# Segment sums of two edge blocks in one visit of TensorE

## The diff under test

The loop on TensorE goes over two blocks at a time: `M1`, `M2`, `M1`, then both `AGG`, then `M2`. Each of the two `AGG` has a PSUM bank of its own: odd blocks the old one, even blocks a bank that only the prologue used. Both register loads stand ahead of the second `M1`, and one branch, on the sum of both counts of further windows, stands behind the first quarter of the second `M2`. On VectorE both `ADD` stand behind `E_LO` of every second visit, with one branch after them; the register loads of the first block stand ahead of `TR`, those of the second behind it.

```diff
-        psA = bank("psA", [P, PIECES, FQ])
+        psA = [psT[1][:, 0:PIECES * FQ].rearrange("p (c f) -> p c f", c=PIECES), bank("psA", [P, PIECES, FQ])]
...
+                    if j == 0 and after_one is not None:
+                        after_one()
...
-            def AGG(b, par, first=False, sets=J):
-                more = pe.value_load(win_row[0:1, bass.ds(4 * b + 1, 1)], min_val=0, max_val=NW - 1)
-                before = pe.snap(extra, min_val=0, max_val=BLOCKS * NW)
+            def AGG(b, par, before=None, sets=J):
                 pe.wait_ge(mlo_done, 2 * b + 2)
                 pe.wait_ge(sel_done, b + 1)
-                if not first:
-                    pe.wait_ge(added, b)
+                if before is not None:
+                    pe.wait_ge(added, b - 1)
                     pe.wait_ge(addedx, before + 1)
                 sum_window(par, sel[par], sets).then_inc(agg_done, 1)
...
             with pe.Fori(0, LOOP) as i:
-                for u in range(2):
-                    b = 2 * i + 3 + u
-                    M1(b, 1 - u, "e")
-                    state = AGG(b - 2, 1 - u)
-                    M2(b - 1, u, "e")
-                    AGGX(b - 2, 1 - u, state)
+                b = 2 * i + 3
+                M1(b, 1, "e")
+                M2(b - 1, 0, "e")
+                more_1, more_0, before = further(b - 2), further(b - 1), so_far()
+                pe.reg_add(any_more, more_1, more_0)
+                pair_more = pe.snap(any_more, min_val=0, max_val=2 * NW)
+                M1(b + 1, 0, "e")
+                AGG(b - 2, 1, before)
+                AGG(b - 1, 0, before)
+                def rest():
+                    with pe.If(pair_more > 0):
+                        AGGX(b - 2, 1, more_1)
+                        AGGX(b - 1, 0, more_0)
+                M2(b, 1, "e", after_one=rest)
...
             def iteration(b, half, u):
+                if u == 0:
+                    w_1 = windows(b - 3)
                 TR(b + 1, half + u, 1 - u)
-                w = windows(b - 2)
+                if u == 0:
+                    w_0 = windows(b - 2)
                 HID_LO(b, u)
-                ADD(b - 2, w)
                 E_LO(b + 1, 1 - u)
+                if u == 0:
+                    ADD(b - 3, 1, w_1)
+                    ADD(b - 2, 0, w_0)
+                    dve.reg_add(any_more, w_1[1], w_0[1])
+                    with dve.If(dve.snap(any_more, min_val=0, max_val=2 * NW) > 0):
+                        ADDX(b - 3, 1, w_1)
+                        ADDX(b - 2, 0, w_0)
                 SEL(b - 1, 1 - u)
                 MSG(b - 1, half - 1 + u, 1 - u)
-                ADDX(b - 2, w)
```

More of the change, by code:

```diff
@@ L127, in gnn_program @@
         part_q = sb("part_q", [P, 1])
-        summed = sb("summed", [P, FQ])
+        summed = [sb(f"summed{i}", [P, FQ]) for i in range(2)]
         ident = sb("ident", [P, P])
@@ L434, in M1, with M2 @@
                     last.then_inc(m1_done, 1)
-            def M2(b, par, kind, first=False, sets=J):
+            def M2(b, par, kind, first=False, sets=J, after_one=None):
                 hi, lo = w2[kind]
@@ L457, in sum_window @@
                     for t in range(P // Q):
-                        last = nc.tensor.matmul(psA[t * Q:(t + 1) * Q, :, :], s[:, j, :],
+                        last = nc.tensor.matmul(psA[par][t * Q:(t + 1) * Q, :, :], s[:, j, :],
                                                 msg_top[par][:, j, :, t * FQ:(t + 1) * FQ],
@@ L461, in sum_window, with further, so_far, AGGX @@
                 return last
-            def AGG(b, par, first=False, sets=J):
-                more = pe.value_load(win_row[0:1, bass.ds(4 * b + 1, 1)], min_val=0, max_val=NW - 1)
-                before = pe.snap(extra, min_val=0, max_val=BLOCKS * NW)
+            def further(b):
+                return pe.value_load(win_row[0:1, bass.ds(4 * b + 1, 1)], min_val=0, max_val=NW - 1)
+            def so_far():
+                return pe.snap(extra, min_val=0, max_val=BLOCKS * NW)
+            def AGG(b, par, before=None, sets=J):
                 pe.wait_ge(mlo_done, 2 * b + 2)
                 pe.wait_ge(sel_done, b + 1)
-                if not first:
-                    pe.wait_ge(added, b)
+                if before is not None:
+                    pe.wait_ge(added, b - 1)
                     pe.wait_ge(addedx, before + 1)
                 sum_window(par, sel[par], sets).then_inc(agg_done, 1)
-                return before, more
-            def AGGX(b, par, state, sets=J):
-                before, more = state
+            def AGGX(b, par, more, sets=J):
+                before = so_far()
                 with pe.If(more > 0):
@@ L497, in _ @@
             pe.wait_ge(wrow_in, 16)
-            state = AGG(0, 0, first=True)
-            AGGX(0, 0, state)
+            more = further(0)
+            AGG(0, 0)
+            AGGX(0, 0, more)
+            any_more = pe.alloc_register("pe_any_further_window")
             with pe.Fori(0, LOOP) as i:
-                for u in range(2):
-                    b = 2 * i + 3 + u
-                    M1(b, 1 - u, "e")
-                    state = AGG(b - 2, 1 - u)
-                    M2(b - 1, u, "e")
-                    AGGX(b - 2, 1 - u, state)
+                b = 2 * i + 3
[12 more added lines that the diff above has]
+                M2(b, 1, "e", after_one=rest)
             b = BLOCKS - 1
+            more, before = further(b - 2), so_far()
             M1(b, 1, "e", sets=JL)
-            state = AGG(b - 2, 1)
+            AGG(b - 2, 1, before)
             M2(b - 1, 0, "e")
-            AGGX(b - 2, 1, state)
+            AGGX(b - 2, 1, more)
             M2(b, 1, "e", sets=JL)
             for par, sets in ((0, J), (1, JL)):
-                state = AGG(b - 1 + par, par, sets=sets)
-                AGGX(b - 1 + par, par, state, sets)
+                more, before = further(b - 1 + par), so_far()
+                AGG(b - 1 + par, par, before, sets)
+                AGGX(b - 1 + par, par, more, sets)
             pe.wait_ge(wlo_done, 3)
@@ L764, in _ @@
             further = dve.alloc_register("dve_further_window")
+            any_more = dve.alloc_register("dve_any_further_window")
             def window_at(w_first, k, last=NW - 1):
@@ L774, in SEL, with sum_pieces, ADD @@
                 nc.vector.tensor_tensor(sel[par][:, :, :], ids, wanted(b), ALU.is_equal).then_inc(sel_done, 1)
-            def sum_pieces():
-                return nc.vector.tensor_reduce(summed[:, :], psA[:, :, :].rearrange("p c f -> p f c"), AX.X, ALU.add)
-            def ADD(b, w):
+            def sum_pieces(par):
+                return nc.vector.tensor_reduce(summed[par][:, :], psA[par][:, :, :].rearrange("p c f -> p f c"),
+                                               AX.X, ALU.add)
+            def ADD(b, par, w, first=False):
                 w_first, _ = w
@@ L783, in ADD, with ADDX @@
                 dve.wait_ge(agg_done, b + 1)
-                sum_pieces().then_inc(sum_done, 1)
+                sum_pieces(par).then_inc(sum_done, 1)
                 dve.wait_ge(sum_done, b + 1)
+                if not first:
+                    dve.wait_ge(added, b)
                 for w, mask in ((w_first, in_first), (w_next, in_next)):
-                    last = nc.vector.scalar_tensor_tensor(window(w), summed[:, :], mask[:, bass.ds(b, 1)], window(w),
+                    last = nc.vector.scalar_tensor_tensor(window(w), summed[par][:, :], mask[:, bass.ds(b, 1)], window(w),
                                                           ALU.mult, ALU.add)
                 last.then_inc(added, 1)
-            def ADDX(b, w):
+            def ADDX(b, par, w):
                 w_first, more = w
@@ L804, in ADDX @@
                         dve.wait_ge(aggx_done, before + k)
-                        sum_pieces().then_inc(sumx_done, 1)
+                        sum_pieces(par).then_inc(sumx_done, 1)
                         dve.wait_ge(sumx_done, before + k)
                         w = window_at(w_first, k)
-                        nc.vector.tensor_tensor(window(w), summed[:, :], window(w), ALU.add).then_inc(addedx, 1)
+                        nc.vector.tensor_tensor(window(w), summed[par][:, :], window(w), ALU.add).then_inc(addedx, 1)
                         with dve.If(more > k):
@@ L920, in _ @@
             dve.wait_ge(acc_zero, 1)
-            ADD(0, w)
+            ADD(0, 0, w, first=True)
             SEL(1, 1, first=True)
             MSG(1, 0, 1)
-            ADDX(0, w)
+            ADDX(0, 0, w)
             iteration(3, 1, 1)
@@ L934, in _ @@
             HID_LO(b, 1, sets=JL)
-            ADD(b - 2, w)
+            ADD(b - 2, 1, w)
             SEL(b - 1, 0)
@@ L945, in _ @@
             dve.wait_ge(own_added, GROUPS)
-            ADDX(b - 2, w)
+            ADDX(b - 2, 1, w)
             dve.wait_ge(mhi_done, 2 * b)
@@ L954, in _ @@
             MSG_REST(b, 1, JL)
-            ADD(b - 1, next_w)
-            ADDX(b - 1, next_w)
```

(6 more changed lines are left out.)

## What the kernel has to compute

```python
h = jnp.maximum(_layernorm(x, axis=-1), 0.0)
e = relu(edge_attr @ We1 + be1) @ We2 + be2      # 82500x256 -> 512 -> 256
msg = relu(h[src] + e)
out_h = segment_sum(msg, dst, num_segments=2500)
out = relu(((1 + eps) * h + out_h) @ Wn1 + bn1) @ Wn2 + bn2
return x + out
```

## The kernel as it stood

| what | value |
|---|---|
| time, median of 3 runs | 2052.04 us (2050.16 to 2052.31) |
| profiled execution: time, span | 2054.36 us, 2052.5 us |
| TensorE busy (matmuls) | 2001.4 us, 98% |
| VectorE busy | 1636.1 us, 80% |
| ScalarE busy | 1220.3 us, 59% |
| GpSimd busy | 849.3 us, 41% |
| chain that ended last | TensorE 95%, VectorE 2% |
| of it, segment sum (L458) | 4% |

### One profiled run, no edit

How to read it: one execution, slowest core, us unless ns; L and a number is a source line. 1 busy time by engine, 2 the same in 40 slices (tenths; PEclk the granted TensorE clock), 3 DMA queues, 4 the chain that set the end, 5 groups by cost and what they waited for, 6 DMA issues and landing times.

```text
span 2052.5 us, 45934 instructions
## 1 busy us (share of the span) xinstructions
PE 2001.4 (98%) x14584; PEld 1742.2 (85%) x14585; DVE 1636.1 (80%) x2412; ACT 1220.3 (59%) x1847; POOL 849.3 (41%) x828
## 2 busy tenths in 40 slices
PE   4899999999999999999999999999999999999969
PEld 4788888888888888888888888888888888888858
DVE  8887888888788788878878878888887887888775
ACT  4665665665666566566566656656656665665643
POOL 4544443444444444344344444434444444443410
PEclk9999999999999999999999999999999999999989
DMA  7455554444444444434444444444444444444222
GB/s 172 114 107 100 97 103 88 82 91 93 82 87 94 85 84 92 89 82 88 96 82 87 94 85 84 91 90 82 88 96 82 86 93 87 84 91 91 64 62 80
DMA packets 396737, 186.03 MB, mean 91 GB/s; under 512 B 363684, under 2 KB 375024, under 8 KB 396722
## 3 DMA queue, kind: packets, MB, share of 16 engines
q1 hardware_dynamic: 362962, 99.03, 26.6%
q0 software_dynamic: 31104, 84.98, 17.3%
q10 hardware_dynamic: 2656, 1.84, 0.4%
HBM read 177.95 MB, written 5.19 MB: 89 GB/s over the span
## 4 chain that ended last, share of the span: by engine, by line
PE 95%; DVE 2%; DMA 1%; SPq 1%; issue 1%; ACT 0%; POOL 0%; ACTq 0%; DVEq 0%; POOLq 0%
PE psM L445 17%; PE psM L446 15%; PE psM L447 15%; PE psH L430 15%; PE psH L432 15%; PE psH L431 15%; PE psA L458 4%; DVE xh L862 1%; DMA xh<-in_x_dram 0%; SPq L275 0%; DMA h_rows<-h_sb 0%; DVE acc L943 0%; DMA hg<-h_rows,idx_now 0%; SPq L268 0%; POOL hg L368 0%
## 5 line engine op out<-in xcount | busy, mean ns | idle before, releaser
L368 POOL DMA_INDIRECT hg<-h_rows,idx_now x648 | 796.9, 1230 | 281.5 <-issue 153.9
L445 PE MATMUL psM<-w2e_hi,hid_hi 128*128 128x256 f32 x2580 | 741.3, 287 | 2.6 <-DVE pre L732 2.6
L447 PE MATMUL psM<-w2e_hi,hid_lo 128*128 128x256 f32 x2580 | 724.5, 281 | 0.0
L446 PE MATMUL psM<-w2e_lo,hid_hi 128*128 128x256 f32 x2580 | 724.4, 281 | 0.0
L430 PE MATMUL psH<-eT_hi,w1e_hi 128*128 128x512 f32 x1296 | 516.2, 398 | 17.0 <-DVE eT_lo L707 13.9
L571 ACT ACTIVATE hid<-psH,b1e 128x512 f32<-128x512 f32 x648 | 442.7, 683 | 149.2 <-DVE hid_lo L724 149.2
L578 ACT ACTIVATE msg<-pre 128x512 f32<-128x512 f32 x322 | 203.4, 632 | 548.9 <-DVE pre L732 548.9
L724 DVE TENSOR_TENSOR hid_lo<-hid,hid_hi 128x512 fp32r<-128x512 f32 x664 | 439.5, 682 | 106.5 <-ACT hid L571 105.9
L431 PE MATMUL psH<-eT_lo,w1e_hi 128*128 128x512 f32 x1296 | 514.3, 397 | 0.0
L432 PE MATMUL psH<-eT_hi,w1e_lo 128*128 128x512 f32 x1296 | 513.8, 396 | 0.0
L445 PEld LDWEIGHTS psM<-w2e_hi,hid_hi 128*128 128x128 f32 x2580 | 487.0, 189 | 29.6 <-issue 29.5
(11 more groups left out here) (97 smaller groups left out, 838.2 us busy)
## 6 DMA issues: line engine op xcount, KB each, us to landing
e_in<-in_edge_attr_dram SPq DMA_DIRECT2D x644, 128.0 KB, 4.1
hg<-h_rows,idx_now POOLq DMA_INDIRECT x648
h_rows<-h_sb SPq DMA_DIRECT2D x5, 512.0 KB, 2.9
h_sb<-xh SPq DMA_DIRECT2D x16, 160.0 KB, 4.8
out_dram<-pre SPq DMA_DIRECT2D x9, 256.0 KB, 2.1
xh<-in_x_dram SPq DMA_DIRECT2D x4, 512.0 KB, 7.4
hg<-in_x_dram SPq DMA_DIRECT2D x4, 512.0 KB, 4.2
hg<-in_L_gnn_We_dram ACTq DMA_DIRECT2D x4, 128.0 KB, 2.7
```

The lines of the kernel that those rows point to most:

```text
L368: pool.indirect_dma_start(out=hg[par][:, j, :], out_offset=None, in_=htab, in_offset=bass.IndirectOffsetOnAxis(ap=idx_now[par][:, j:j + 1] ...
L445: nc.tensor.matmul(ps, hid_hi[par][:, k, c], hi[:, k, :], start=(k == 0), stop=False)
L446: nc.tensor.matmul(ps, hid_hi[par][:, k, c], lo[:, k, :], start=False, stop=False)
L447: last = nc.tensor.matmul(ps, hid_lo[par][:, k, c], hi[:, k, :], start=False, stop=(k == KH - 1))
```

## Measured

Slower: a run takes 4.2% more time than it did.

The changed kernel takes 2136.62 us (2136.24 to 2137.42), against 2052.18 us for the kernel before: a ratio of 1.0415, with a 95% interval of 1.0402 to 1.0428. It is slower by 84 us, or 1.07 us for each of the 79 pairs; 2028 us had been forecast, within 2020 to 2049.

What follows compares the result with a forecast made beforehand. The prediction took TensorE to bound the edge loop, with all its work on the path. Saving 0.32 us for each of 79 pairs, 25 us, from the earlier kernel's 2052.18 us gave 2028 us, range 2020 to 2049.

Steps and rivals of the forecast that it cites:

- register loads on TensorE: TensorE's two register loads, now behind second-layer matmuls that pass twice as fast; claimed as a possible part of a 0.5 us stall per pair.
- one branch on VectorE: In VectorE's even visit: one exposed branch adds to the delay of `pre`; harmless unless it costs over 1 us.
- VectorE is not the bound: VectorE's even visits carry two adds, yet it does not bound; `pre` starts some 0.3 us late plus one exposed branch.
- a slack of 1.3 us: Between ScalarE's `hid` chunk ending at 1005.99 and the fourth chunk of matmuls needing it at 1007.3; claimed to cover VectorE's delay.
- The gain on TensorE: At the segment sums: one entry and exit of 0.34 us goes, perhaps 0.02 returns; 0.32 us per pair, 25 us.
- The other side: Slower case, chance 0.13: TensorE stalls 0.5 us per pair, costing 40 us against 25 saved, near 2067 us.

## Review

### Why the prediction was wrong

**The main cause.** VectorE makes one visit per block, and the change puts the register loads of two blocks into every second visit, with the loop's jump right ahead of them. Neither block's loads hide in full behind the operation they follow: VectorE stands 0.99 us idle ahead of the transpose and 0.43 us behind it, 1.42 us per pair. With each block's loads put back behind the transpose of its own visit, which also turns the loop so that the jump stands ahead of the visit without both adds, and all else as changed, the kernel took 2028.4 us instead of 2136.6, against 2051.4 for the kernel before. With the loop turned and the loads left where the change has them it took 2077.0: 60 of the 108 us go with the jump ahead of the loads, 49 with the place of the loads.

**What VectorE's loads cost was not priced at all.** The prediction weighed register loads on TensorE only, and one branch on VectorE. TensorE's loads turned out free (2027.8 us with the two moved apart, one behind each first layer, against 2028.4), and the new branch on VectorE shows as about 0.1 us. A pair of loads on VectorE's queue took 1.30 to 1.46 us in the changed kernel. In the kernel before they ran behind a transpose of 1.24 us with no idle time after it; I took what leaves no idle time for what doesn't cost. The trace of the kernel before has them, asked by the line of the load (duration in ns: least, median, most):

```profile
L760 DVEq FUSED_REGOPS  x240: 81/190/206, 68.3 to 1980.9; - x120
L760 DVEq TENSOR_LOAD <-win_row x162: 303/309/551, 67.7 to 1980.6; - x162
```

From these rows, 0.31 us for a load and 0.19 us for the register operation, one block's two loads come to an estimated 1.0 us at least, and the change puts two blocks' loads around one transpose.

**"VectorE is not the bound" was the step that failed.** The prediction held that with both adds in one visit `pre`, VectorE's first operation on the second layer's output, starts some 0.3 us late instead of waiting 0.56 us for TensorE, and that a slack of 1.3 us between ScalarE's `hid`, the output of the first layer's relu, and the matmuls that need it covers this and the branch. But VectorE and ScalarE form a ring of operations that wait for each other in turn, and its room was the 0.56 to 0.76 us per visit in which `pre` waited for TensorE. I read that 0.56 us as a wait that would vanish harmlessly. The change asked for more than the 1.32 us of both visits: the lower part of the edges, no longer behind an add, now waits 0.35 us for ScalarE in each visit, 0.69 us per pair, and the loads take 1.42 us. Per pair the ring's own time went from some 22.5 us (23.9 from one transpose to the second after it, less two waits of 0.68) to 24.9, 2.4 us more; these two are 2.1 of it, the new branch is about 0.1, and the rest was not taken apart. About 1.0 us of the 2.4 was not covered by room, and the kernel lost 1.07 us per pair. TensorE's own pace became 0.29 us shorter per pair, which takes as much from the room. Without the loads' share the ring just fits under it: with the loads put back, only 0.16 us of waiting was left. So the other changes cost nothing by themselves, and the exposed loads almost their full length (1.37 us per pair of 1.42). In the old kernel, which still had its room, the same placement of the loads cost only 0.51 us per pair, 40 us in all.

**The gain on TensorE was right.** The prediction sized one segment sum between the large matmuls at 0.64 us, of which 0.32 us would be saved per pair, 25 us in all. The traces show 0.29 us, and with the loads put back the kernel gained 23 us. One sum kept the large matmuls' stream apart for 0.64 us, the second one behind it adds 0.35, so the way in and out of the small matmuls is paid once. The Trainium skill, TensorEngine Tiling (Array Packing), Key Properties, says that changing the tiling mode drains TensorE; the 0.29 us fit that, though no run separates the drain from weight loads that nothing hides.

**The other side was named with the wrong carrier.** The prediction's way to a slower kernel was a stall of TensorE by 0.5 us per pair, from its own loads and branch or a late `hid`, near 2067 us. `hid` did stall it, 0.88 us late at the fourth chunk, but as the end of VectorE's chain, and the lower part of the edges was late as well; the ring, not one stall, set the time. Setting the exposed 1.42 us of one visit against its 0.56 to 0.76 us of room gives a slower kernel at once; the exposed length itself is known from the changed kernel's trace only.

### What to carry to other kernels

Work of an engine's queue, register loads and jumps above all, was free here only as far as an operation already handed over was still running: of 2.11 us of jump, loads and waits, from 1010.21 to 1012.32, 0.99 us stayed exposed. Measure the operation against the queue's whole list (jump, loads, waits), and spread loads one block to a long operation. Ask the trace for the line of a load even where no idle time shows it. When an engine is "not the bound", look for the smallest wait in its ring with its partner engine, per turn and not summed over turns: that is the room, and a change that makes the bounding engine faster shrinks it, here by 0.29 us per pair.

### What the runs showed of the hardware

A register load from SBUF shows on VectorE's queue as a TENSOR_LOAD of 0.31 us and a register operation of about 0.2 us behind it. Two loads with their address work took 1.30 to 1.46 us in the changed kernel, longer than a transpose of 128x1024 (1.24 us).

The loop's jump took 0.40 us there: 0.06 us for the branch, 0.24 us with nothing on record, and 0.10 us for a register operation. The branch, asked by its line (ns):

```profile
L962 DVEq COMPARE_BRANCH  x78: 50/56/56, 113.1 to 2031.9; - x78
```

The Trainium skill, Advanced Engine Details and Errata, Control Flow Timing, gives about 108 ns for a compare-and-branch. The branch itself took 56 ns here, and 0.30 us with the gap behind it; the measurement decides.

In the old kernel with only VectorE's loads moved, the gap behind the jump was 0.11 us. Runtime: NRT & Kernel Launch, Instruction fetch mechanics, in the Trainium skill says that a taken branch out of the fetched window stalls on fetching its target by DMA. The profile of the changed kernel counts 15 packets on its instruction queues in the whole execution, against 78 jumps of this loop, so a fetch at every jump does not show there, and the cause of the gap stays open.
